# Four graph layers with layernorms on eight Trainium2 cores: first layernorm in units of two batches, graph products of the groups in turn, queries copied first

## The chip, the cores and the metric

The kernel runs on the eight NeuronCores of one Trainium2 chip. Each core takes 8 of the 64 batches and works alone; there is no traffic between cores. The metric is the device time in microseconds of the slowest core, the median of several executions. Each core has TensorE (PE; its weight loads are listed as PEld), VectorE (DVE), ScalarE (ACT), GpSimd (POOL) and SyncE (SP, which only issues transfers here), each with its own queue worked off in program order. They meet only at semaphores.

## The reference, cut to what matters

x is 64 x 128 nodes x 128 features, adj 128 x 128. Four layers follow one another, each `x = layernorm(x + layer(x))` over the features:

```python
# layer 0: attention over E = 256 edges with 4 heads
Xq, Xv = H @ W_lin.T, H @ W_val.T
e  = einsum(leaky_relu(Xq[src] + Xq[dst], 0.2), a) + log(adj[src, dst] + 1e-8)
ex = exp(e - segment_max(e)[src]); attn = ex / segment_sum(ex, src)[src]
y  = segment_sum(attn * Xv[dst], src) @ W_out.T
# layer 1
h = relu(adj @ (x @ Wg0 + bg0))
h = relu(adj @ (h @ Wg1 + bg1))
# then for p = 1..4 an LSTM over windows of p nodes replaces every p-th node of h
# layer 2: two graph convolutions; layer 3: causal attention with adj as added mask
```

## The kernel before

A core's 8 batches form two groups of four (`G = 2`, `GRP = 4`); one PSUM bank holds one group as 128 x 512 floats, and `bank(g, k)` is bank 4g + k. `tile(ap, b)` is the 128 columns of one batch, `one_half` 256 columns. Everything is straight-line code in one function `build`, with one block per engine; the order of the text is the order of that engine's queue, and every dependence is a written semaphore (`S["name"]`, counted up by `then_inc`, awaited by `wait_ge`). An f32 matmul shows as two records in the trace; operands stored as F32R take one pass, so products that must keep precision there are made from a high part (the F32R copy) and a low part (the remainder).

**Front.** SyncE issues idx, xT of group 0, the whole of `early` (`we`: wval, adj, adjT, wout, 256 KB), xT of group 1, then lb, rb, x0, the LSTM weights and `wl` (L306 to L318). TensorE warms up (L454), makes the queries of group 0 (L463), sorts the edges with permutation matmuls (L473 to L484), and then gathers q_hi and q_lo onto the edges (L501). ScalarE first takes log_adj from adj (L825), then q_hi (L829), then copies of the sorted rows. GpSimd builds the one-hot rows and the causal mask from adj (L371).

**End of layer 0.** TensorE gathers the values to the edges (L551), transposes the exponentials (L565), sums them per source (L574), writes the residual input x0 as f32 into bank 1 of each group (L556), and aggregates wv per source (L586), one group after the other. VectorE divides (L1072, attT L1073) and multiplies into wv, one instruction per group and edge half (L1077). ScalarE copies y_s (L877), TensorE projects it back on top of x0 (L442 through `project`), and then issues six fill matmuls (L454). Before it takes the statistics VectorE prepares the small rows of layer 1: one_rows, gate_bias, rb_lo, rb_rows, rs_hi, rs_lo, rs_rows, rs_plain (L1085 to L1100), which fold the biases and adj's row sums into the products.

**First layernorm.** Per group of four batches: `bn_stats` and `bn_aggr` on VectorE (`moments_of`, L1116 and L1119), Ln and Exp on ScalarE (`inverse_root`, L884 and L887), then x1, of group 0 on VectorE (L1123), of group 1 on ScalarE (L893, with a shift from VectorE, L1128).

**Layer 1's graph products.** Spread over adjT (ax1), weights wg0, relu (h1), spread over adjT_plain (ah1), weights wg1 (L613), relu into h_all; each step is done for both groups before the next one starts. The copies are ScalarE's but for ax1 of group 0 and h_all of group 1. The LSTM units follow (`UNITS`, `products` at L623, gate tanh L908, cell L1151, new h L1169), then layers 2 and 3, which the change leaves as they are but for semaphore counts.

Of the kernel before, what the change touches and what calls it, by code (L numbers as in the profile page):

```python
# [33 lines left out]
KEEP_WARM = 6  # L34
# [11 lines left out]
def build(nc, B, E, HEADS, SKIPS, xt, xn, idx, w_q, early, late, lstm_w, lbias, row_bias, const, out):  # L46
# [16 lines left out]
    with ctx:  # L63
# [10 lines left out]
        def sb_early(name, shape, dt=F32):  # L74
# [6 lines left out]
        x0 = sb("x0", [P, B, P])  # L81
        idx_i = sb("idx_i", [P, E + 2 * EC], I32)
        wq = sb("wq", [P, P])
        we = sb("we", [P, 4 * P])
        wval, adj, adjT, wout = (we[:, k * P:(k + 1) * P] for k in range(4))
# [87 lines left out]
            for n, at in zip(later, places + [None] * len(later))]  # L173
# [15 lines left out]
        names = ("warm_ok s_idx s_wq s_early s_late s_x0 s_rows s_const s_lb swide_ok rbhi_ok u_ok x2w_ok "  # L189
# [3 lines left out]
                 "x1_ok ax1_mm ax1_ok ax1v_ok h2v_ok maskhi_ok masklo_ok h1_mm h1_ok ah1_mm ah1_ok h2_mm h2_ok rs_mm rs_ok rsrows_ok w3_mm w3_ok "  # L193
# [13 lines left out]
        def half_number(g, h):  # L207
            return 2 * g + h + 1
# [120 lines left out]
        def _(pool):  # L329
# [37 lines left out]
            pool.wait_ge(S["s_early"], 16)  # L367
# [16 lines left out]

            pool.wait_ge(S["maskhi_ok"], 1)
# [25 lines left out]
            def other_x3(g):  # L411
                pool.wait_ge(S["rstd_ok"], 4 + half_number(g, 1))
# [4 lines left out]
            def first_results(h):  # L417
                pool.wait_ge(S["rstd_ok"], 8 + half_number(0, h))
# [15 lines left out]
        def _(pe):  # L434
# [53 lines left out]
            def values(g):  # L488

                for b in range(GRP):  # L490
# [21 lines left out]
            pe.wait_ge(S["s_early"], 16)  # L512
# [42 lines left out]
            def residual_input(g):  # L555
                mm(bank(g, 1), ident[:], x0[:, g * GRP:(g + 1) * GRP, :].rearrange("p b n -> p (b n)"),  # L556
                   start=True, stop=False, skip_group_check=True)
# [21 lines left out]
            pe.wait_ge(S["s_x0"], 16)  # L579
            for g in range(G):  # L580
                residual_input(g)
            for g in range(G):
                pe.wait_ge(S["wv_ok"], g + 1)
                for b in range(GRP):
# [4 lines left out]
            for g in range(G):  # L589
                pe.wait_ge(S["y_ok"], g + 1)  # L590
                project(bank(g, 1), y_s[:, g, :], wout, start=False).then_inc(S["r1_mm"], 1)

            keep_warm(KEEP_WARM, bank(1, 2))
# [4 lines left out]


            for g in range(G):  # L600
                project(bank(g, 2), x1[:, g, :], adjT, ready=("x1_ok", "x1s_ok")[g]).then_inc(S["ax1_mm"], 1)
# [803 lines left out]
```

## Time and profile before

| | us |
|---|---|
| median of 3 runs | 114.56 (114.20 to 115.09) |
| the profiled execution | 114.39 |
| its span, slowest core (6) | 112.7 |
| spans of the other cores | 111.6 to 112.3 |
| busy on core 6: PE, DVE, ACT, POOL | 101.5, 69.3, 68.2, 23.7 |
| DMA | 4.93 MB, nearly all before 17 us |

The page and the views are of one execution, on the slowest core unless another is named. Times in a timeline are microseconds from the start of the span. An entry in square brackets is the idle time of that engine before the instruction and what ended it. "xN" after a group is the number of records, and its time is the busy time of them together, the pipeline's tail among it, so that groups on one engine overlap a little. The chain of waits follows the work that ended last back from the end, at each step to what released it.

### The profile page before, as it was taken

The numbers are of one execution on the slowest core, as the hardware profiler recorded it, in microseconds if no ns is written. First come the engines' busy times: TensorE is split into PE (matmuls) and PEld (weight loads), VectorE is DVE, ScalarE is ACT, GpSimd is POOL, SyncE is SP. The second block draws the span as 40 slices with busy tenths as digits, with TensorE's granted clock in tenths as the row PEclk, the third lists the DMA queues.
The fourth block names the chain that finished last, engine by engine and source line by source line (L and its number), as shares of the span: only waits on it lengthen the run. The fifth ranks groups of instructions, "written<-read, shape, count | busy, mean of one in ns | idle before, by whom it ended". The sixth has DMA issues, their size and how long they took to land.

```text
span 112.7 us, 1894 instructions; the slowest of 8 cores (111.6 to 112.7 us)
## 1 busy us (share of the span) xinstructions
PE 101.5 (90%) x662; PEld 84.4 (75%) x662; DVE 69.3 (61%) x244; ACT 68.2 (61%) x189; POOL 23.7 (21%) x52
## 2 busy tenths in 40 slices
PE   6998998999899999899989998999979999999700
PEld 2377876598599346689979997999968999989600
DVE  0672984999920225446375748566785667978970
ACT  3017988022656889468676876877567263486751
POOL 6747500100000006600000000000065305050460
PEclk9999999999999999999999999999999999999996
DMA  2999991000000000000000000000000000000004
GB/s 66 151 300 309 311 344 45 0 3 0 0 0 6 0 3 3 0 0 0 0 0 6 0 0 0 0 0 6 0 0 0 3 0 0 6 0 3 0 0 186
DMA packets 2314, 4.93 MB, mean 44 GB/s; under 512 B 512, under 2 KB 896, under 8 KB 2304
## 3 DMA queue, kind: packets, MB, share of 16 engines
q1 hardware_dynamic: 2016, 4.74, 14.2%
q8 instruction: 5, 0.08, 0.3%
q10 hardware_dynamic: 288, 0.07, 0.3%
q14 instruction: 5, 0.04, 0.1%
HBM read 4.28 MB, written 0.52 MB: 43 GB/s over the span
## 4 chain that ended last, share of the span: by engine, by line
PE 57%; DVE 20%; ACT 11%; DMA 5%; issue 2%; SPq 1%; ACTq 0%; DVEq 0%
PE ps L623 22%; PE ps L442 5%; DMA we<-early 5%; ACT gate_t L908 4%; DVE wv L1077 2%; PE ps L501 2%; DVE stats L1116 2%; ACT tanh_c L917 2%; PE ps L648 2%; PE ps L613 2%; PE ps L691 2%; PE ps L704 2%; PE ps L732 2%; PE ps L681 2%; PE ps L699 2%
## 5 line engine op out<-in xcount | busy, mean ns | idle before, releaser
L908 ACT ACTIVATE gate_t<-ps,gate_bias 128x128 f32<-128x128 f32 (+3 forms) x72 | 25.3, 421 | 4.6 <-PE ps L623 4.0
L623 PE MATMUL ps<-hid,lw 128*128 128x128 f32 (+2 forms) x96 | 15.2, 307 | 0.5 <-DVE hid L1169 0.4
L623 PEld LDWEIGHTS ps<-hid,lw 128*128 128x128 f32 x96 | 13.4, 191 | 1.5 <-DVE hid L1169 1.1
L623 PE MATMUL ps<-h_all,lw 128*128 128x256 f32 (+1 forms) x40 | 11.9, 450 | 0.0
L623 PEld LDWEIGHTS ps<-h_all,lw 128*128 128x128 f32 x40 | 7.5, 188 | 4.5 <-issue 3.3
L917 ACT ACTIVATE tanh_c<-gate_t 128x128 f32<-128x128 f32 (+2 forms) x18 | 6.2, 344 | 7.2 <-DVE gate_t L1159 6.3
L623 PE MATMUL ps<-h_quads,lw 128*128 128x128 f32 x60 | 7.9, 278 | 0.5 <-DVE h_quads L1169 0.5
L404 POOL TENSOR_TENSOR rstd<-var_eps,mhalf 128x4 f32<-128x4 f32 x1 | 1.0, 1040 | 34.1 <-DVE var_eps L1200 34.1
L884 ACT ACTIVATE log_var<-moments,ln_eps 128x2 f32<-128x2 f32 (+1 forms) x12 | 3.5, 293 | 7.6 <-DVE moments L1210 5.0
L623 PEld LDWEIGHTS ps<-h_quads,lw 128*128 128x128 f32 x60 | 7.2, 192 | 0.9 <-DVE h_quads L1169 0.9
L623 PE MATMUL ps<-h_thirds,lw 128*128 128x168 f32 x44 | 7.2, 311 | 0.4 <-DVE h_thirds L1169 0.4
L1154 DVE SCALAR_TENSOR_TENSOR input_gated<-gate_t 128x128 f32<-128x128 f32 (+2 forms) x12 | 3.9, 327 | 5.6 <-ACT gate_t L908 5.6
L623 PEld LDWEIGHTS ps<-h_thirds,lw 128*128 128x128 f32 x44 | 6.7, 188 | 0.7 <-issue 0.6
L454 PE MATMUL ps<-warm 128*128 128x512 bf16 x18 | 6.0, 500 | 1.1 <-DVE warm L1006 1.1
L1169 DVE SCALAR_TENSOR_TENSOR hid<-gate_t,tanh_c 128x128 f32<-128x128 f32 (+2 forms) x12 | 3.9, 328 | 4.9 <-ACT tanh_c L917 4.9
L393 POOL COPY h_thirds<-h_all 128x168 f32<-128x168 f32 x2 | 1.2, 614 | 23.6 <-DVE h_all L1169 23.6
L1151 DVE SCALAR_TENSOR_TENSOR gate_t<-gate_t 128x512 f32<-128x512 f32 (+3 forms) x8 | 3.7, 456 | 3.4 <-ACT gate_t L908 3.3
L454 PEld LDWEIGHTS ps<-warm 128*128 128x128 bf16 x18 | 2.1, 123 | 4.1 <-issue 2.4
L1123 DVE TENSOR_SCALAR x<-ps,moments,rstd 128x128 f32<-128x128 f32 x12 | 4.2, 402 | 1.6 <-ACT rstd L887 1.6
L414 POOL TENSOR_SCALAR x<-u_s,moments,rstd 128x128 f32<-128x128 f32 x4 | 3.1, 792 | 8.5 <-ACT rstd L887 8.5
L1143 DVE TENSOR_SCALAR h_all<-ps 128x512 f32<-128x512 f32 x1 | 0.7, 692 | 6.1 <-PE ps L613 6.1
L877 ACT ACTIVATE y_s<-ps 128x512 f32<-128x512 f32 x2 | 1.2, 598 | 5.3 <-PE ps L586 5.3
(212 smaller groups left out, 240.8 us busy)
## 6 DMA issues: line engine op xcount, KB each, us to landing
lw<-lstm_w SPq DMA_DIRECT2D x3, 512.0 KB, 11.0
wl<-late SPq DMA_DIRECT2D x1, 704.0 KB, 10.2
xT<-xt SPq DMA_DIRECT2D x2, 256.0 KB, 5.2
x<-xn SPq DMA_DIRECT2D x1, 512.0 KB, 7.5
out<-o_s SPq DMA_DIRECT2D x2, 256.0 KB, 2.3
we<-early SPq DMA_DIRECT2D x1, 256.0 KB, 6.1
lw<-lstm_w SPq DMA_DIRECT2D x1, 256.0 KB, 7.8
rb<-row_bias SPq DMA_DIRECT2D x1, 192.0 KB, 6.0
```

What stands on the lines that cost most here:

```text
L414: nc.gpsimd.tensor_scalar(tile(x3[:, g, :], b), tile(u_s[:, g, :], b), moments[:, 2, g, b, 0:1], rstd[:, 2, g, b:b + 1], ALU.subtract, ALU ...
L442: m = mm(tile(dst, b), tile(src_s, b), w, start=start, stop=True, skip_group_check=not start)
L454: mm(at, warm[:], per_group_row(warm[:]), start=True, stop=True)
L501: m = mm(bank(g, 2 + half)[:, b * E:(b + 1) * E], part[:, g * GRP + 2 * half + b, :], endsT, start=part is q_hi and b == 0, stop=part is q ...
L623: m = mm(gate_at(k, g, q), lw[:, mat, q, :], h, start=opens and opens_bank(k, q), stop=True, skip_group_check=True)
L884: activation(log_var[:, j, g, of], moments[:, j, g, of, 1], ACT.Ln, bias=ln_eps[:, 0:1] if j == 2 else ln_eps[:, 1:2]).then_inc(S["root_ok ...
L908: m = activation(gate_out(k, g, q), gate_at(k, g, q), ACT.Tanh, scale=0.5 if p == 1 else 0.25, bias=gate_bias[:, p - 1, q:q + 1])
L917: activation(tanh_of(k, g), cell_of(k, g), ACT.Tanh, scale=0.5).then_inc(S["l_tanh"], 1)
L1123: return v.tensor_scalar(tile(dst, b), src(b), moments[:, j, g, b, 0:1], rstd[:, j, g, b:b + 1], ALU.subtract, ALU.mult)
L1151: v.scalar_tensor_tensor(out=cell, in0=i, scalar=1.0, in1=gg, op0=ALU.add, op1=ALU.mult).then_inc(S["l_cell"], 1)
L1154: v.scalar_tensor_tensor(out=input_gated[:, g, 0:w], in0=i, scalar=1.0, in1=gg, op0=ALU.add, op1=ALU.mult)
L1169: return v.scalar_tensor_tensor(out=out, in0=one, scalar=1.0, in1=other, op0=ALU.add, op1=ALU.mult)
```

## The change

- `early` is stored as adj, wval, adjT, wout. adj is a transfer of its own (64 KB, semaphore s_adj) between the two halves of xT; the other 192 KB follow. ScalarE copies q_hi of group 0 before log_adj.
- x0 is split: ScalarE makes x0_hi of both groups, VectorE x0_lo of group 0 (ahead of its wait for the totals), GpSimd x0_lo of group 1. The residual input becomes two F32R matmuls of 256 columns per half group, in banks 1 and 2.
- wv is multiplied, aggregated and projected back by halves (two batches). y_s is copied whole for group 0, by halves for group 1. The six fill matmuls go.
- rb_lo and rs_lo move to GpSimd, rs_hi to ScalarE, one_rows and gate_bias on VectorE behind the graph copies. VectorE waits for GpSimd (rowlow_ok) ahead of rb_rows.
- The first layernorm is done in four units of two batches on VectorE, with a root each on ScalarE. ScalarE normalises only the last unit.
- The graph products of the two groups take turns; h1 of both groups and ax1, ah1 of group 1 are copied by VectorE, ax1 and ah1 of group 0 by ScalarE. The last product of group 1 is issued between the first and second gate of the first LSTM unit. The table of the tanh is loaded ahead of the ah1 copy.

The core of the diff, in which renamed counts of semaphores are left out:

```diff
@@ sync
                 if g == 0:
-                    sp.dma_start(we[:], early).then_inc(S["s_early"], 16)
+                    sp.dma_start(we[:, 0:P], early[:, 0:P]).then_inc(S["s_adj"], 16)
+            sp.dma_start(we[:, P:], early[:, P:]).then_inc(S["s_early"], 16)
@@ gpsimd
+            pool.wait_ge(S["x0hi_ok"], 2)
+            nc.gpsimd.tensor_tensor(x0_lo[:, batches(1), :], x0[:, batches(1), :], x0_hi[:, batches(1), :],
+                                    ALU.subtract).then_inc(S["x0lo1_ok"], 1)
+            pool.wait_ge(S["s_const"], 16)
+            pool.wait_ge(S["rbhi_ok"], 1)
+            done(nc.gpsimd.tensor_tensor(rb_lo[:], rb[:], rb_hi[:], ALU.subtract))
+            nc.gpsimd.tensor_scalar(rb_lo[:], rb_lo[:], m_lo2, None, ALU.mult)
+            done(nc.gpsimd.tensor_tensor(rs_lo[:], rs_s[:], rs_hi[:], ALU.subtract))
+            nc.gpsimd.tensor_scalar(rs_lo[:], rs_lo[:], m_lo1, None, ALU.mult).then_inc(S["rowlow_ok"], 1)
             pool.wait_ge(S["maskhi_ok"], 1)
             nc.gpsimd.tensor_tensor(mask_lo[:], mask[:], mask_hi[:], ALU.subtract).then_inc(S["masklo_ok"], 1)
@@ tensor
+            residual_input(0, 0)
+            residual_input(1, 0)
+            aggregate(0, 0)
+            aggregate(0, 1)
+            residual_input(0, 1)
+            aggregate(1, 0)
+            pe.wait_ge(S["y_ok"], 1)
+            project_back(0, 0)
+            project_back(0, 1)
+            pe.wait_ge(S["y_ok"], 2)
+            aggregate(1, 1)
+            residual_input(1, 1)
+            project_back(1, 0)
+            pe.wait_ge(S["y_ok"], 3)
+            project_back(1, 1)
...
+            first_spread(0, 0, "x1_ok", 1)
+            first_spread(0, 1, "x1_ok", 3)
+            second_bias(0)
+            first_spread(1, 0, "x1_ok", 5)
+            first_weights(0)
+            first_spread(1, 1, "x1s_ok", 1)
+            second_bias(1)
+            second_spread(0)
+            first_weights(1)
+            second_weights(0)
+            second_spread(1)
...
+                if (k, g) == UNITS[0]:
+                    products(k, g, 0, nodes(k, g), 0, True, True, (SLOT_I,))
+                    second_weights(1)
+                    products(k, g, 0, nodes(k, g), 0, True, True, (SLOT_G, SLOT_O))
+                    continue
@@ scalar
             high_queries(0)
+            act.wait_ge(S["ones_ok"], 1)
+            act.wait_ge(S["s_adj"], 16)
+            activation(log_adj[:], adj, ACT.Ln, bias=eps_col[:]).then_inc(S["logadj_ok"], 1)
...
-            copy(rs_s[:], ps[:, 4, 0:P]).then_inc(S["rs_ok"], 1)
+            copy(rs_s[:], ps[:, 4, 0:P])
+            copy(rs_hi[:], ps[:, 4, 0:P]).then_inc(S["rs_ok"], 1)
+            act.wait_ge(S["s_x0"], 16)
+            for g in range(G):
+                copy(x0_hi[:, batches(g), :], x0[:, batches(g), :]).then_inc(S["x0hi_ok"], 1)
...
+            first_root(1)
+            act.wait_ge(S["y_mm"], 4)
+            copy(y_s[:, 1, HALF:BANK], bank(1, 0)[:, HALF:BANK]).then_inc(S["y_ok"], 1)
+            first_root(2)
+            first_root(3)
+            act.wait_ge(S["ax1_mm"], 2)
+            copy(ax1[:, 0, :], bank(0, 0)).then_inc(S["ax1_ok"], 1)
+            first_root(4)
@@ vector
+            dve.wait_ge(S["x0hi_ok"], 1)
+            v.tensor_tensor(x0_lo[:, batches(0), :], x0[:, batches(0), :], x0_hi[:, batches(0), :],
+                            ALU.subtract).then_inc(S["x0lo0_ok"], 1)
             dve.wait_ge(S["total_mm"], 1)
...
+            dve.wait_ge(S["rowlow_ok"], 1)
             v.scalar_tensor_tensor(out=rb_rows[:], in0=rb_hi[:], scalar=m_hi2, in1=rb_lo[:], op0=ALU.mult, op1=ALU.add)
...
+            x1_moments(0, 0)
+            x1_moments(0, 1)
+            new_x1(0, 0)
+            x1_moments(1, 0)
+            new_x1(0, 1)
+            x1_moments(1, 1)
+            new_x1(1, 0)
+            dve.wait_ge(S["rstd_ok"], 4)
+            minus_mean(0, 1, x1_shift[:, 2:GRP], slice(2, GRP)).then_inc(S["x1shift_ok"], 1)
+            dve.wait_ge(S["h1_mm"], 1)
+            v.tensor_scalar(h1[:, 0, :], bank(0, 3), 0.0, None, ALU.max).then_inc(S["h1v_ok"], 1)
+            dve.wait_ge(S["ax1_mm"], 4)
+            v.tensor_copy(ax1[:, 1, :], bank(1, 0)).then_inc(S["ax1_ok"], 1)
```

In the new functions, `residual_input(g, half)` waits for that group's x0_lo and issues the x0_hi and the x0_lo matmul of the half; `aggregate(g, half)` waits for that half of wv; `project_back(g, half)` is two matmuls with wout; `first_spread(g, half, ...)` is two with adjT, each waiting for its own x1 tile; `first_weights`, `second_spread` and `second_weights` are a group's products with wg0, adjT_plain and wg1. `x1_moments(g, h)` is the statistics of one half, `new_x1(g, h)` its two normalised tiles.

## Rows read from the trace of the kernel before

**Rows 1.** The cores: us from first to last instruction, granted clock.
```profile
core 5: 112.1 us, clock 0.992
core 6: 112.7 us, clock 0.991
```

**Rows 2.** Chain of waits, core 6: start us, us, what.
```profile
7.90 0.40 ACT log_adj L825
...
8.92 0.70 PE ps L501 x4
...
18.23 0.47 PE ps L551 x2
...
22.23 1.29 DVE wv L1077 x2
...
29.77 1.60 PE ps L442 x8
...
38.16 2.71 PE ps L623 x6
```

**Rows 3.** Timeline, TensorE, core 0, front: start, us, instructions, [idle before].
```profile
7.72 0.39 PE L484 MATMUL ps<-end_oh,perm 128*128 128x128 bf16 x4
7.91 0.72 PE L501 MATMUL ps<-endsT,q_hi 128*128 128x256 f32 x4
```

**Rows 4.** Timeline, TensorE, core 6, front.
```profile
7.83 0.39 PE L484 MATMUL ps<-end_oh,perm 128*128 128x128 bf16 x4
```

**Rows 5.** Timeline, VectorE, core 6, 19 to 30 us.
```profile
19.80 0.36 DVE L1072 RECIPROCAL inv_total<-ps 128x32 f32<-128x32 f32 x1 [1.30 <-PE ps L574]
20.19 0.19 DVE L1073 TENSOR_TENSOR attT<-ex_t,inv_total 128x32 f32<-128x32 f32 x1
...
24.96 0.62 DVE L1093 SCALAR_TENSOR_TENSOR rb_rows<-rb_hi,cst,rb_lo 128x384 fp32r<-128x384 f32 x1
...
26.66 0.44 DVE L1100 SCALAR_TENSOR_TENSOR rs_plain<-rs_hi,cst,rs_lo 128x128 fp32r<-128x128 f32 x1
26.94 0.87 DVE L1116 BATCH_NORM_STATS2 stats<-ps 128x6 f32<-128x128 f32 x4
...
29.33 0.70 DVE L1123 TENSOR_SCALAR x<-ps,moments,rstd 128x128 f32<-128x128 f32 x2
```

**Rows 6.** Timeline, TensorE, core 6, 20 to 28 us.
```profile
20.08 1.88 PE L556 MATMUL ps<-x,ident 128*128 128x512 f32 x4
21.80 3.83 PE L586 MATMUL ps<-by_src,wv 128*128 128x128 f32 x32
25.46 2.01 PE L442 MATMUL ps<-we,y_s 128*128 128x128 f32 x16
```

**Rows 7.** Timeline, TensorE, core 7, front.
```profile
8.61 1.16 PE L463 MATMUL ps<-wq,xT 128*128 128x128 f32 x8 [0.34 <-DMA xT<-xt]
```

**Rows 8.** Timeline, VectorE, core 5, at attT.
```profile
19.38 0.37 DVE L1073 TENSOR_TENSOR attT<-ex_t,inv_total 128x32 f32<-128x32 f32 x1
```

**Rows 9.** Timeline, ScalarE, core 6, 17 to 32 us.
```profile
17.73 0.51 ACT L866 CAST rb_hi<-rb 128x384 fp32r<-128x384 f32 x1
...
23.85 0.60 ACT L877 ACTIVATE y_s<-ps 128x512 f32<-128x512 f32 x1 [4.09 <-PE ps L586]
...
28.26 0.30 ACT L884 ACTIVATE log_var<-moments,ln_eps 128x4 f32<-128x4 f32 x1 [2.00 <-DVE moments L1119]
...
30.21 1.50 ACT L893 ACTIVATE x<-ps,x_shift,rstd 128x128 f32<-128x128 f32 x4 [0.23 <-DVE x_shift L1128]
```

**Rows 10.** GpSimd's groups, core 6: xcount | busy us, mean ns.
```profile
L380 POOL TENSOR_SCALAR reset<-step 128x255 f32<-128x255 f32 x1 | 0.9, 878 | 0.1
L382 POOL TENSOR_TENSOR log_pick<-log_row,dst_src 128x256 f32<-128x256 f32 x1 | 0.7, 730 | 1.0 <-ACT log_row L853 1.0
```

**Rows 11.** Timeline, GpSimd, core 5, at mask_lo.
```profile
19.25 0.45 POOL L386 TENSOR_TENSOR mask_lo<-mask,mask_hi 128x128 fp32r<-128x128 f32 x1 [6.34 <-ACT mask_hi L871]
```

**Rows 12.** Core 2, last 17 us: stretch, length, busy by engine, granted clock.
```profile
95.00:112.00 17.00, 10.32 (x80) 9.25 (x77) 11.80 (x53) 9.23 (x38) 4.72 (x6) 0.87 0.09 32
```

More of the change, by code:

```diff
@@ L33 @@
 WARM_UP = 12
-KEEP_WARM = 6
 STRIP = 32
@@ L81, in build @@
         x0 = sb("x0", [P, B, P])
+        x0_hi, x0_lo = sb("x0_hi", [P, B, P], F32R), sb("x0_lo", [P, B, P], F32R)
         idx_i = sb("idx_i", [P, E + 2 * EC], I32)
@@ L84, in build @@
         we = sb("we", [P, 4 * P])
-        wval, adj, adjT, wout = (we[:, k * P:(k + 1) * P] for k in range(4))
+        adj, wval, adjT, wout = (we[:, k * P:(k + 1) * P] for k in range(4))
         wl = sb("wl", [P, 11 * P])
@@ L578, in _, with aggregate @@
             at_targets(1, 1)
[L579 to L584, printed above, removed]
+            def aggregate(g, half):
+                pe.wait_ge(S["wv_ok"], 2 * g + half + 1)
+                for b in (2 * half, 2 * half + 1):
                     for c in range(EC):
@@ L588, in _, with project_back @@
                 m.then_inc(S["y_mm"], 1)
[L589 to L593, printed above, removed]
+            def project_back(g, half):
+                for b in range(2):
+                    m = mm(tile(bank(g, 1 + half), b), tile(y_s[:, g, :], 2 * half + b), wout, start=False, stop=True,
+                           skip_group_check=True)
+                m.then_inc(S["r1_mm"], 1)
+            residual_input(0, 0)
[13 more added lines that the diff above has]
+            project_back(1, 1)
             pe.wait_ge(S["rsrows_ok"], 1)
@@ L822, in _ @@
             load_set("natural_log")
-            act.wait_ge(S["ones_ok"], 1)
-            act.wait_ge(S["s_early"], 16)
-            activation(log_adj[:], adj, ACT.Ln, bias=eps_col[:]).then_inc(S["logadj_ok"], 1)
             def high_queries(g):
@@ L860, in _ @@
             high_values(1)
+            act.wait_ge(S["ident_ok"], 1)
+            copy(ident_r[:], ident[:])
             act.wait_ge(S["diff_ok"], 1)
@@ L869, in _ @@
             act.wait_ge(S["mask_ok"], 4)
[L870 removed]
             copy(mask_hi[:], mask[:]).then_inc(S["maskhi_ok"], 1)
[L873 to L879 removed]
+            for n, g, lo, hi in ((2, 0, 0, BANK), (3, 1, 0, HALF)):
+                act.wait_ge(S["y_mm"], n)
+                copy(y_s[:, g, lo:hi], bank(g, 0)[:, lo:hi]).then_inc(S["y_ok"], 1)
             def inverse_root(j, g, n, of=slice(0, GRP)):
@@ L1140, in _, with stats_of, collect @@
-            dve.wait_ge(S["ax1_mm"], 1)
-            v.tensor_copy(ax1[:, 0, :], bank(0, 2)).then_inc(S["ax1v_ok"], 1)
+            def stats_of(j, g, h, src):
+                for b in range(2 * h, 2 * h + 2):
+                    m = v.bn_stats(stats[:, j, g, b, :], src(b))
+                return m
+            def collect(j, g, h, after):
+                dve.wait_ge(S["own_dve"], after)
+                for b in range(2 * h, 2 * h + 2):
+                    m = v.bn_aggr(moments[:, j, g, b, :], stats[:, j, g, b, :])
+                m.then_inc(S["mv_ok"], 1)
@@ new lines, in marked, with r1_tile, x1_moments, new_x1 @@
+            def marked(ins):
+                own[0] += 1
+                ins.then_inc(S["own_dve"], 1)
+                return own[0]
+            def r1_tile(g):
+                return lambda b: tile(bank(g, 1 + b // 2), b % 2)
+            def x1_moments(g, h):
+                dve.wait_ge(S["r1_mm"], half_number(g, h))
+                collect(0, g, h, marked(stats_of(0, g, h, r1_tile(g))))
+            def new_x1(g, h):
+                dve.wait_ge(S["rstd_ok"], half_number(g, h))
+                for b in range(2 * h, 2 * h + 2):
+                    normalise_tile(0, g, b, r1_tile(g), x1[:, g, :]).then_inc(S["x1_ok"], 1)
```

145 lines of the change are left out of this document (61 added, 84 removed).

## The prediction

> **What bounds the kernel now.** I read the spans of all cores first, then the chain of waits of the slowest core, then the timelines of each engine over the stretch that the change touches, and other cores' timelines beside it. Core 6 ends last, at 112.7, core 5 0.6 earlier [rows 1]. In the chain the reader is to see three pieces. At the front ScalarE takes log_adj first, which waits for `early` to land at about 7.85, and only then the copy q_hi; TensorE needs q_hi for L501, which starts at 8.92 [rows 2]. TensorE's own earlier work is issued by about 8.05, since on core 0, where nothing is late, L501 starts at 7.91, 0.19 after the L484 group does [rows 3]; on core 6 that group starts at 7.83 [rows 4]. Next, from the totals at 19.80 to the first x1 tile at 29.7, the chain is VectorE alone: reciprocals and wv until 23.52, row preparations until 26.94, statistics of both groups, one normalised tile [rows 2, 5]. TensorE's own work for that stretch, aggregation and projection back, ends by 27.5 [rows 6]. Last, from 29.77 to 40.87 the chain is TensorE without a pause (the products of L442, L613 and the first gates of L623), and the recurrent stage follows [rows 2].
>
> **Front.** q_hi no longer stands behind log_adj, and adj comes as a quarter of the bytes. q_hi can start as soon as the queries are done, which stand in TensorE's queue ahead of the sorting matmuls that L484 closes, so L501 is bound by TensorE's own queue: 7.83 + 0.19 = 8.02 against 8.92, a gain of 0.9 on core 6 [rows 2, 3, 4]. The whole kernel ends with its slowest core, and the others bound this gain. Core 7 has q_hi in time but waits 0.34 for the second half of xT [rows 7]; that transfer now has 192 KB less ahead of it, so this wait should go as well. Core 5 is 0.81 ahead of core 6 at attT (19.38 against 20.19 [rows 5, 8]) and has a span of 112.1 all the same [rows 1]. It gains almost nothing here, so after this edit the slowest core is at about 112.0 and the span gains 112.7 - 112.0 = 0.7. Both ends: 0 (a transfer stays late) and 0.9. The queue of SyncE issues one transfer more, so lb, rb, x0 and the weights go out about 0.4 to 0.5 later; x0 is first read at 20.08 and nothing waits for it [rows 6]. The rest of `early` is first read behind both groups' edge products in TensorE's queue.
>
> **Weighted values and residual input.** wv is made by halves: eight VectorE instructions of 256 columns for four of 512, where a pair of 512 takes 1.29 [rows 2]. I bound the extra fixed cost of each by 0 and 0.15 and take 0.07, so 0.3 more in all; wv ends at 23.8 instead of 23.52, but its four parts are ready at 21.2, 21.9, 23.1 and 23.8. The residual input was four f32 instructions of 512 columns, 1.88 together [rows 6]; as hi and lo parts in the fast format it is eight matmuls of 256 columns, of which L551 does 1024 columns in 0.47 [rows 2], so 2048 in 0.94. I take 0.25 for each half of a group. Half of it runs before wv is there, the rest between aggregations where TensorE waits anyway. The hi copies of x0, two of about 0.6, fall into ScalarE's wait of 4.09 before y_s [rows 9]. The lo subtraction of group 0, 0.7 on VectorE, falls into its wait of 1.30 for the totals before 19.80 [rows 5].
>
> **VectorE's row work.** Gone from between wv and the statistics are one_rows, gate_bias, rb_lo twice, rs_hi and rs_lo twice, to ScalarE, GpSimd or a later place. The stretch from 23.52 to 26.94 is 3.42. Left are rb_rows, rs_rows and rs_plain: 0.62 for the first, and from its start to the first statistics about 1.1, since rs_plain starts 0.28 before the statistics do [rows 5]. So the statistics could start at 23.8 + 1.1 = 24.9. The first half of r1 must be there: aggregation of a half is a quarter of 3.83 (0.93), so half 0 runs 21.2 to 22.1, half 1 to 23.05, the copy y_s takes 0.60 to 23.75 [rows 6, 9] while the first half of group 1 runs (23.3 to 24.2); projecting back a half is a quarter of 2.01 (0.5), so r1 is there at 24.7. It fits.
>
> **Layernorm in units of two.** Eight batches of statistics and collection ran from 26.94 to 29.33, 0.60 for two; one more seam makes it 0.66. Two normalised tiles take 0.65 to 0.70 [rows 5]. ScalarE's root is two steps of at most 0.30 [rows 9]. In turn on VectorE: unit 1 to 25.55, unit 2 to 26.2, tiles of unit 1 to 26.85, unit 3 to 27.5, tiles of unit 2 to 28.1, unit 4 to 28.8, tiles of unit 3 to 29.45. TensorE aggregates the last half from 25.15 to 26.1, projects group 1 back by 27.3, then has the bias rows (0.45, again 1024 columns) and from 27.75 the first spread, group 0 of which is done by 28.7, where it began at 29.77 before. The tile pair of unit 3 is waited for until 29.45.
>
> **Graph products in turn.** From there I laid out the queue with 0.92 for a product of one group, half of 2.01 without its tail [rows 6], and 0.9 for a gate or a second weight, a third of 2.71 [rows 2]: first_weights(0) 29.75 to 30.65 (its ax1 copy is done at 29.35), last spread to 31.15 (ScalarE's two tiles, 0.37 each [rows 9], are done at 30.9), bias 31.35, second_spread(0) 31.45 to 32.4 behind VectorE's relu of 0.7, first_weights(1) to 33.3, second_weights(0) to 34.2, second_spread(1) to 35.1, the first gate to 36.0, second_weights(1) to 36.9, two gates to 38.7. Each copy of 0.6 to 0.7 lies under the other group's product of 0.9. The same three gates ended at 38.16 + 2.71 = 40.87 before [rows 2]. Gain 2.2. From there the queue of units is unchanged, and ScalarE's first gates were bound by these products too, so the 2.2 stays to the end. The table load, moved ahead of ah1, has 30.9 to 32.4 for itself.
>
> **What the moved work costs.** GpSimd now does x0_lo of group 1, rb_lo twice, rs_lo twice, then mask_lo. ScalarE starts rb_hi at 17.73 [rows 9] and will do rs_hi and the two x0_hi in its place, about 1.4, so GpSimd starts at 19.1. It shows 0.45 and 0.730 for a subtraction or product of 128 and 256 columns, 0.878 for a scalar product of 255 [rows 10, 11]. Carried on by their slopes, 0.9 to 1.3 + 0.8 to 1.0 + 1.2 to 1.6 + 0.5 + 0.5 to 0.6 = 3.9 to 5.0, so rowlow_ok comes at 23.1 to 24.2, where VectorE wants it at 23.8: 0 to 0.4 lost. More comes from a collision. On core 5 attT on VectorE took 0.37 while GpSimd's mask_lo ran from 19.25 to 19.70, where core 6's takes 0.19 [rows 5, 8, 11]: it ended 0.05 after mask_lo did. attT reads two SBUF operands, and so do x0_lo and rb_rows. Now GpSimd is busy without a pause from 19.1 to 24, so attT at 20.19 and at 22.1 starts inside an instruction of about 1 us, and rb_rows can start inside mask_lo (0.45). The lower end is 0 (each starts at a seam), the upper end the rest of an instruction each time, about 0.9 + 1.2 + 0.4 = 2.5. I take 0.8, a third of the upper end, as neither the seam nor the worst place is likely three times. VectorE is the bound here, so it counts in full. The Trainium skill, SBUF — State Buffer, section Who interferes with whom, states that a VectorE instruction with two SBUF inputs and a GpSimd instruction that reads SBUF exclude each other, and the second to issue blocks until the first ends. By that rule the loss is the whole rest of the instruction each time, up to 2.5, and the time up to 114.0; core 5's row agrees with the rule, and which share of 2.5 it brings hangs on the starts.
>
> **The sum.** Gain 0.7 + 2.2, loss 0.8: 2.1. The profiled execution took 114.39 (span 112.7 and 1.7 around it); 114.39 - 2.1 = 112.3. The median of the runs, 114.56, is 0.17 higher, less than their own spread, and I leave it out.
>
> **Rivals.** First, the collision costs nothing (the instructions meet at seams, rowlow_ok is early): 114.39 - 2.9 = 111.5. For it speaks that core 6's attT took 0.19; against it that one GpSimd instruction ran in that stretch before, and five will; chance 0.20. Second, GpSimd becomes the bound: attT is blocked for most of an instruction twice, the rows come late by the upper sum, and mask_lo blocks rb_rows; 1.8 lost in place of 0.8: 113.3. For it speaks that the estimate of GpSimd's end is within 0.4 of VectorE's need; against it that the instructions blocking attT also finish meanwhile; chance 0.18. Third, the front does not act because xT or adj is no earlier: 113.0; core 7's wait is the row for it, chance 0.05. Fourth, slower than before: the clock. The six fill matmuls go. Core 2 shows a mean granted clock of 0.87 over its last 17 us, where TensorE was busy for 10.32 of them [rows 12], so the lower level of 1.2 GHz occurs where TensorE pauses. If the lower level came in the graph products, t us of it would lose t / 2: it decides from 2 x 2.1 = 4.2 us on, and 7 us give 115.8. By my layout TensorE is busy for about 6.6 of the 7.1 us from 20.2 to 27.3 and nearly always after, so this has a chance of 0.04. That the change does nothing is not a case: VectorE's 2.3 us of row work lie on the chain in the open.
>
> **Chances and range.** The forecast, with 0.3 to 1.3 lost, 111.8 to 112.8, has 0.50. With the first and second rival the range is 111.2 to 113.6; a little of each tail is left out, with the fourth. One per cent is 1.15 us, about what a measurement of this kernel can tell from no change, so faster means below 113.4: 0.50 + 0.20 + 0.05 + two thirds of 0.18 = 0.87; the same 0.09 (the rest of the second, and small mishaps); slower 0.04.
>
> **What the profile will show.** Front right: ScalarE's q_hi before log_adj, and L501's first group without a wait on any core. VectorE right: about 1.1 from the end of wv to the first statistics, the first x1 tile near 25.7 to 26.5 after the front's gain. Collision: attT longer than 0.19, rb_rows late behind rowlow_ok. Graph right: L442 and second_weights without gaps over 0.1, the first three gates done about 2.2 less the collision earlier relative to the totals. It would be wrong if the waits between units of two cost more than the 0.05 to 0.1 that I gave them, if the granted clock falls below 1 before the last stage, or if the slowest core is set by a late transfer elsewhere.

## The result, and the profile after

| | before | changed |
|---|---|---|
| median of the runs | 114.66 us (4 runs) | 113.16 us (113.08 to 113.22, 4 runs) |
| ratio, 95% interval | | 0.9875 [0.9852, 0.9898] |
| profiled execution | 114.39 us, span 112.7, core 6 last | 113.22 us, span 111.5, core 1 last |
| totals (inv_total) to the first `hid` | 26.74 us | 25.67 us |
| first `hid` to the end | 66.1 to 66.5 us | 66.1 to 66.4 us |

The kernel is faster by 1.2 to 1.5 us, a little over one per cent. The forecast said 112.3, 0.9 too low; the range, 111.2 to 113.6, holds the result. The last two rows, taken on every core as the distance between two instructions of VectorE, show where it came from: 1.07 us between the totals and the first LSTM state, the same on all cores within 0.05 (before, core 5 with its longer attT had 26.91), and nothing behind it. The rest is the front, and 0.07 just ahead of the totals: the reciprocal starts 1.16 after the first matmul of the totals before and 1.09 after it now, on every core, and no run shows why. Executions in which some cores are slowed, one each of e1, e2, e3 and e8 (126.5, 115.56, 116.13 and 126.69 us), are left out of the medians and ratios below.

The last and the first core to end (compare [rows 1]); between them lie 0.7 us, where before the cores ended from 111.6 to 112.7:

```profile
core 1: 111.5 us, clock 0.990
core 4: 110.8 us, clock 0.986
```

The chain of waits of core 1 in the changed kernel (compare [rows 2]): start us, us, what.

```profile
1.11 5.30 PE ps L464 x12
...
19.28 0.91 issue
20.20 1.02 POOL rb_lo L391
21.31 1.24 POOL rb_lo L392
23.08 0.61 POOL rs_lo L394
23.72 0.80 DVE rb_rows L1149
...
31.14 0.70 DVE h L1222
31.88 2.05 PE ps L452 x16
...
37.78 1.73 PE ps L669 x4
```

Three things are new. The chain begins with the warm-up matmuls and then TensorE's own queue; log_adj and the transfer of `early` are gone from it. From 20.20 to 23.72 it runs over GpSimd's rows. And in the graph products, where before TensorE alone stood, there is one hand-off over VectorE (h, L1222).

VectorE of core 1 (compare [rows 5, 8]): start, duration, instruction, [idle before].

```profile
19.51 0.36 DVE L1135 RECIPROCAL inv_total<-ps 128x32 f32<-128x32 f32 x1 [0.41 <-PE ps L587]
19.90 0.39 DVE L1136 TENSOR_TENSOR attT<-ex_t,inv_total 128x32 f32<-128x32 f32 x1
20.32 1.41 DVE L1142 TENSOR_TENSOR wv<-ps,attT 128x256 f32<-128x256 f32 x4
...
22.04 0.19 DVE L1136 TENSOR_TENSOR attT<-ex_t,inv_total 128x32 f32<-128x32 f32 x1
22.27 1.42 DVE L1142 TENSOR_TENSOR wv<-ps,attT 128x256 f32<-128x256 f32 x4
23.72 0.80 DVE L1149 SCALAR_TENSOR_TENSOR rb_rows<-rb_hi,cst,rb_lo 128x384 fp32r<-128x384 f32 x1
...
24.99 0.46 DVE L1185 BATCH_NORM_STATS2 stats<-ps 128x6 f32<-128x128 f32 x2
...
28.96 0.70 DVE L1175 TENSOR_SCALAR x<-ps,moments,rstd 128x128 f32<-128x128 f32 x2
```

GpSimd of core 1 beside it:

```profile
18.90 1.34 POOL L387 TENSOR_TENSOR x_lo<-x,x_hi 128x512 fp32r<-128x512 f32 x1 [5.41 <-ACT x_hi L921]
20.20 1.01 POOL L391 TENSOR_TENSOR rb_lo<-rb,rb_hi 128x384 f32<-128x384 f32 x1
21.31 1.24 POOL L392 TENSOR_SCALAR rb_lo<-rb_lo,cst 128x384 f32<-128x384 f32 x1
...
23.65 0.46 POOL L396 TENSOR_TENSOR mask_lo<-mask,mask_hi 128x128 fp32r<-128x128 f32 x1
```

The statistics begin 5.48 after the totals' reciprocal (24.99 - 19.51), where it was 7.14 before (26.94 - 19.80, [rows 5]). The first attT took 0.39 instead of 0.19 and ended at 20.29, 0.05 after GpSimd's x_lo did; rb_rows took 0.80 instead of 0.62 and started when mask_lo had 0.39 still to run. The second attT took 0.19 in the middle of GpSimd's tensor_scalar (21.31 to 22.55). So the collision lengthened VectorE by 0.20 + 0.18 = 0.38, on all eight cores alike. Besides, rs_lo on GpSimd ends at 23.68, so that rb_rows starts 1.45 after the second half of wv does; with earlier rows (e5 below) that distance is 1.33, so the rows are 0.12 late.

TensorE of core 1 from the last x1 tiles on:

```profile
29.40 0.81 PE L630 MATMUL ps<-we,x 128*128 128x128 f32 x4 [0.25 <-DVE x L1175]
30.04 1.06 PE L452 MATMUL ps<-wl,ax 128*128 128x128 f32 x8
30.93 0.61 PE L630 MATMUL ps<-we,x 128*128 128x128 f32 x4
31.30 0.48 PE L634 MATMUL ps<-rs_plain,rb_rows 128*128 128x512 f32 x1
31.88 1.16 PE L452 MATMUL ps<-wl,h 128*128 128x128 f32 x8
32.88 1.06 PE L452 MATMUL ps<-wl,ax 128*128 128x128 f32 x8
33.77 1.07 PE L647 MATMUL ps<-ah,wl 128*128 128x512 f32 x2
34.72 1.16 PE L452 MATMUL ps<-wl,h 128*128 128x128 f32 x8
35.71 1.02 PE L669 MATMUL ps<-h_all,lw 128*128 128x512 f32 x2
36.66 1.12 PE L647 MATMUL ps<-ah,wl 128*128 128x512 f32 x2
```

Two gates follow at 37.62 and end at 37.78 + 1.73 = 39.51. From the start of the statistics that is 14.52; the layout of the prediction has 38.7 - 24.9 = 13.8. Starts are the thing to read here, since the durations overlap: second_spread(0) (31.88) starts 6.89 after the statistics where the layout has 6.55, and the seven starts behind it are 0.89 to 1.00 apart where the layout has 0.9 to 0.95. The bias product before it starts at 31.30 and was given 0.22 in the layout (half of the 0.45 for two), so up to 0.36 of the 0.58 between their starts is a wait for the relu h.

The same distance before was 40.87 - 26.94 = 13.93 [rows 2, 5]. So the statistics begin 1.66 earlier against the totals (7.14 - 5.48), but the three gates end only 1.07 earlier (40.87 - 19.80 = 21.07 against 39.51 - 19.51 = 20.00): 0.59 is given back between the two. What the change gained is VectorE's shorter way to the statistics; the part from the statistics on is longer than before. It now begins 2.3 before TensorE is done with projecting back (26.18 + 1.14 = 27.32), where it was 0.5 before (25.46 + 2.01 = 27.47 [rows 6]).

### The profile page after: what moved, and what is told of

Its sections match the earlier page's. It is cut to its first block, busy times and chain, and to the rows that moved or that the text cites. A ratio compares the mean times of both kernels' runs of the same rounds, so it can differ in the third digit from the quotient of the medians.

```text
span 111.5 us, 1907 instructions; the slowest of 8 cores (110.8 to 111.5 us)
## 1 busy us (share of the span) xinstructions
PE 100.7 (90%) x660; PEld 84.7 (76%) x660; DVE 71.5 (64%) x249; ACT 67.9 (61%) x192; POOL 28.5 (26%) x57
## 4 chain that ended last, share of the span: by engine, by line
PE 61%; DVE 17%; ACT 13%; POOL 3%; issue 3%; ACTq 0%; DVEq 0%
PE ps L669 21%; ACT gate_t L968 5%; PE ps L464 5%; PE ps L452 4%; DVE stats L1185 2%; PE ps L512 2%; ACT tanh_c L977 2%; PE ps L694 2%; PE ps L473 2%; PE ps L647 2%; PE ps L742 2%; PE ps L783 2%; PE ps L755 2%; PE ps L732 2%; PE ps L750 2%
## 5 line engine op out<-in xcount | busy, mean ns | idle before, releaser
L936 ACT ACTIVATE log_var<-moments,ln_eps 128x2 f32<-128x2 f32 x14 | 4.1, 294 | 6.8 <-DVE moments L1191 6.8
L464 PE MATMUL ps<-warm 128*128 128x512 bf16 x12 | 5.3, 632 | 1.1 <-DVE warm L1066 1.1
L1175 DVE TENSOR_SCALAR x<-ps,moments,rstd 128x128 f32<-128x128 f32 x14 | 4.9, 400 | 1.6 <-ACT rstd L939 1.6
L464 PEld LDWEIGHTS ps<-warm 128*128 128x128 bf16 x12 | 1.6, 144 | 3.9 <-issue 2.8
L596 PE MATMUL ps<-by_src,wv 128*128 128x128 f32 x32 | 4.2, 278 | 0.3 <-DVE wv L1142 0.3
L877 ACT CAST q_hi<-ps 128x512 fp32r<-128x512 f32 x2 | 1.2, 586 | 5.4 <-PE ps L473 5.4
```

What stands on the lines that cost most here:

```text
L464: mm(at, warm[:], per_group_row(warm[:]), start=True, stop=True)
L596: m = mm(tile(bank(g, 0), b), tile(wv[:, g, c, :], b), src_oh[:, c, :], start=c == 0, stop=c == EC - 1)
L936: activation(log_var[:, j, g, of], moments[:, j, g, of, 1], ACT.Ln, bias=ln_eps[:, 0:1] if j == 2 else ln_eps[:, 1:2]).then_inc(S["root_ok ...
L1175: return v.tensor_scalar(tile(dst, b), src(b), moments[:, j, g, b, 0:1], rstd[:, j, g, b:b + 1], ALU.subtract, ALU.mult)
```

## The experiments

They ran on three chips, e0 to e3, e4 to e7 and e8 to e11, and each is compared with the kernel before on its own chip, whose medians there were 114.27, 114.30 and 114.32. Times of runs on different chips are therefore compared by their ratios. "Stage" is the time from the totals to the first `hid`, in the profiled execution, the same on all cores within 0.03 unless told.

| run | median us | ratio to before, 95% | stage us |
|---|---|---|---|
| e0_changed | 113.09 | 0.9899 [0.9883, 0.9914] | 25.67 |
| e1_front_alone | 114.14 | 0.9990 [0.9978, 1.0003] | 26.74, four cores 26.83 to 26.88 |
| e2_front_undone | 113.26 | 0.9915 [0.9899, 0.9932] | 25.67 |
| e3_no_fill | 115.97 | 1.0149 [1.0134, 1.0165] | 26.73, three cores 28.1 to 28.4, one 26.82 |
| e4_warm_9 | 114.43 (all 11) | none; lowest run 112.65 | 25.67 |
| e5_rows_first | 113.08 | 0.9888 [0.9875, 0.9901] | 25.57 |
| e6_one_division | 113.11 | 0.9890 [0.9875, 0.9905] | 25.67 |
| e7_rows_and_division | 113.20 | 0.9899 [0.9886, 0.9911] | 25.80 |
| e8_by_step | 115.47 | 1.0095 [1.0078, 1.0112] | 28.02 |
| e9_h1_halves | 112.95 | 0.9877 [0.9863, 0.9890] | 25.44 |
| e10_rows_halves | 112.66 | 0.9856 [0.9841, 0.9870] | 25.34 |
| e11_rows_halves_warm11 | 112.50 | 0.9839 [0.9824, 0.9853] | 25.34 |

**The changed kernel again, beside the others.**

> The changed kernel again, as the reference for the runs beside it on the same chip. Its earlier ratio to the kernel before was 0.9875 (0.9852 to 0.9898); both theories expect the same here. The profile is read for one thing: whether the start of the first edge product (L512), which was between 8.09 and 8.80 over the cores, moves with the end of the warm-up matmuls from execution to execution (theory: yes, they end between 5.4 and 6.2) or stays (rival: it is fixed by the transfers).

It gains 1.2 here. Its queries start between 5.16 and 6.21, on one core after a wait of 0.50 for xT, and its first edge products between 7.66 and 8.62; the later a core's queries, the later its edge product, so the start moves from core to core and from execution to execution, as the theory said.

**The front: alone, and taken out.** e1 is the kernel before with only these edits, e2 the changed kernel without them.

```diff
-                    sp.dma_start(we[:], early).then_inc(S["s_early"], 16)
+                    sp.dma_start(we[:, 0:P], early[:, 0:P]).then_inc(S["s_adj"], 16)
+            sp.dma_start(we[:, P:], early[:, P:]).then_inc(S["s_early"], 16)
...
-            activation(log_adj[:], adj, ...)      # ahead of q_hi
+            activation(log_adj[:], adj, ...)      # behind high_queries(0)
```

> The kernel before with the front of the change alone: adj as its own transfer ahead of the second half of xT, q_hi copied before log_adj. The prediction's step says 0.7 us faster than before (ratio 0.994). Rival: TensorE's warm-up and its own queue bound the front in most executions, so that only 0.0 to 0.3 comes (ratio 0.997 to 1.000).

> The changed kernel with the front of before. Theory (front worth 0.7): 0.7 slower than the changed kernel run beside it. Rival (front worth little): within 0.3 of it.

e1 gains 0.13 against the kernel before (its ratio's interval holds 1), and e2 is 0.17 slower than e0 (their intervals overlap). So the front is worth 0.1 to 0.2, not told apart from nothing, where the prediction had 0.7. Why can be read at TensorE's queue of the changed kernel, core 5:

```profile
1.11 5.30 PE L464 MATMUL ps<-warm 128*128 128x512 bf16 x12 [1.11 <-DVE warm L1066]
6.21 1.15 PE L473 MATMUL ps<-wq,xT 128*128 128x128 f32 x8
...
8.28 0.39 PE L494 MATMUL ps<-end_oh,perm 128*128 128x128 bf16 x4
8.48 0.72 PE L512 MATMUL ps<-endsT,q_hi 128*128 128x256 f32 x4
```

L512 is no longer behind q_hi, it follows L494 by 0.20, but the queue itself is late: the twelve warm-ups take 5.10 up to the start of the queries at 6.21, 0.425 each, about twice the 0.23 to 0.24 from one product of 512 columns to the next at L561 (16.46, 16.70, 16.93). That is the lower of the two clock levels, read from the durations, as the column of the granted clock prints 1.00 here. Core 4's warm-ups let the queries start at 5.81, and core 6 of the kernel before began them at 5.58. Which cores have this changes from one profiled execution to the next. First edge products of the changed kernel start between 8.09 and 8.80, those of the kernel before between 7.55 and 8.92. Taking ScalarE's delay away uncovers TensorE's. Nor would earlier warm-ups alone be enough. On core 6 of the changed kernel they let the queries start at 5.41, and the sorting then waits for the one-hot rows, which GpSimd makes from idx, so that L512 starts at 8.50 all the same:

```profile
5.41 1.13 PE L473 MATMUL ps<-wq,xT 128*128 128x128 f32 x8
7.22 0.60 PE L483 MATMUL ps<-perm,end_oh 128*128 128x256 bf16 x4 [0.68 <-POOL end_oh L364]
```

(The four cores with a longer stage in e1 are those where mask_lo, in the order of before, fell on attT: 0.28 to 0.34 for it instead of 0.19. What attT is longer, the stage is longer.)

**Fewer fill and warm-up matmuls.** e3 is the kernel before without the six fill matmuls, e4 the changed kernel with nine warm-ups.

```diff
-            keep_warm(KEEP_WARM, bank(1, 2))
...
-WARM_UP = 12
+WARM_UP = 9
```

> The kernel before without its six fill matmuls (KEEP_WARM) and nothing else changed. Theory: they only fill TensorE's wait for VectorE, so the time is the same within 0.2 us and the granted clock stays 1.00 from 27 to 40 us. Rival (they hold the clock): the granted clock falls below 1.00 between 27 and 38 us and the kernel is slower by over 0.5 us.

> The changed kernel with 9 instead of 12 warm-up matmuls. Theory (the front is bound by the warm-up matmuls, which end at 6.2 on cores whose clock rises late, while xT is there at about 5.4): the first edge product starts up to 0.7 earlier on those cores and the kernel is 0.3 to 0.6 faster than the changed kernel (ratio to before 0.985 to 0.987). Rival (the clock then rises later still and the queries and sorting run at the lower level): no gain or up to 0.5 slower (0.990 to 0.994).

In the order of before the fill matmuls are needed. Stretches of e3 on core 1 and core 0: stretch, length, busy time of PE, PEld, DVE, ACT, POOL (instructions), granted clock, DMA share, GB/s.

```profile
27.00:30.00 3.00, 1.18 (x6) 0.62 (x5) 2.93 (x19) 1.27 (x5) 0.00 (x0) 1.00 0.00 0
30.00:33.00 3.00, 3.00 (x14) 2.83 (x14) 1.03 (x3) 1.24 (x4) 0.00 (x0) 0.53 0.00 0
33.00:36.00 3.00, 3.00 (x25) 2.91 (x24) 0.00 (x0) 1.60 (x3) 0.00 (x0) 0.90 0.00 0
```

```profile
30.00:33.00 3.00, 3.00 (x27) 2.92 (x26) 0.69 (x1) 1.63 (x4) 0.00 (x0) 1.00 0.00 0
```

On cores 1, 2 and 5 the pause of TensorE (on core 1 it waits 1.82 for the first x tile) between projection and first spread is followed by about 3 us near the lower level (14 matmuls in 3 us against 27), which costs 1.4 to 1.6 in the stage. The others keep the full clock, core 0 after the same wait of 1.82, so the pause alone does not decide it. The rival holds: the granted clock fell on three of eight cores, and the slowest core counts. The changed kernel drops the same fill and stays at 1.00 from 27 to 39 us on all eight cores; TensorE's longest waits there are the 0.25 before 29.40 and the one for the relu, at most 0.36 (core 1). Core 1, changed kernel:

```profile
27.00:30.00 3.00, 2.75 (x18) 2.24 (x18) 2.60 (x14) 1.48 (x5) 0.00 (x0) 1.00 0.00 0
30.00:33.00 3.00, 2.90 (x25) 2.58 (x25) 1.89 (x6) 2.09 (x3) 0.00 (x0) 1.00 0.00 0
```

With nine warm-ups most cores end at 110.1 to 111.1, but in 10 of 11 executions one or two end at 112.4 to 113.0. On core 4, one of these:

```profile
1.11 4.02 PE L464 MATMUL ps<-warm 128*128 128x512 bf16 x9 [1.11 <-DVE warm L1066]
5.82 2.04 PE L473 MATMUL ps<-wq,xT 128*128 128x128 f32 x8 [0.68 <-DMA xT<-xt]
```

TensorE idles 0.68 for xT and the queries then take 2.04, on core 0 1.05; its first edge product starts at 9.95 instead of 7.6 to 8.4. The stage is 25.67 on this core too, so all of the loss is in the front. Its granted clock prints 1.00 there too; that its queries and sorting ran at the lower level is read from their durations, and only in this execution. That the other nine executions lost their 2 us in the same way is likely, not shown. Both expectations missed: neither a gain of 0.3 to 0.6 nor a loss of at most 0.5 came, but 1.3 lost against e0. The warm-ups thus bound the front from both sides: twelve hold the queries of some cores up to 6.21, and nine leave a core slow in the queries and the sorting.

**The collision with GpSimd.** e5 lets GpSimd make the rows first, x0_lo after them; e6 has one reciprocal and one attT for both groups; e7 both.

```diff
+            copy(rb_hi[:], rb[:]).then_inc(S["rbhi_ok"], 1)      # ScalarE, ahead of exp
...
-            nc.gpsimd.tensor_tensor(x0_lo[:, batches(1), :], ...)   # ahead of the rows
+            nc.gpsimd.tensor_tensor(x0_lo[:, batches(1), :], ...)   # behind rs_lo
...
-            residual_input(1, 0)
             aggregate(0, 0)
             aggregate(0, 1)
             residual_input(0, 1)
             aggregate(1, 0)
+            residual_input(1, 0)
```

```diff
-                done(v.reciprocal(inv_total[:, g], totals[:, :, :, own_heads]))
+            done(v.reciprocal(inv_total[:], totals))
+            done(v.tensor_tensor(attT[:], ex_t[:], inv_total[:], ALU.mult))
```

> The changed kernel with GpSimd's row work first and its x0_lo after it; ScalarE's rb_hi ahead of the exponential, TensorE's residual input of group 1 after the third aggregation. Nothing is left out. Theory (GpSimd's x0_lo lengthens attT by 0.20 and its mask_lo lengthens rb_rows by 0.18, and rowlow_ok comes as late as wv): attT of group 0 at 0.19, rb_rows at 0.62, 0.3 to 0.4 from the totals to the recurrent stage less than the 25.66 of the changed kernel; ratio 0.9865. Rival (those lengthenings are hidden elsewhere): 25.6 to 25.7 as before, ratio 0.990.

> The changed kernel with one reciprocal and one attT for both groups in place of two each. It takes about 0.5 of VectorE's work off the way to wv. Theory (GpSimd's rowlow_ok at 23.69 is a second bound of the same length): wv ends 0.4 earlier and VectorE then waits for rowlow_ok that long; 0.0 to 0.1 gained, ratio 0.989 to 0.990. Rival (VectorE alone is the bound): 0.4 gained, ratio 0.9865.

> Both edits together: GpSimd's rows first, and one division. Theory: with rowlow_ok out of the way the division counts too, 0.38 + 0.45 = 0.8 less from the totals to the recurrent stage (24.8 against 25.66), ratio 0.983, as long as r1 of the first half is there; TensorE has it about 0.9 after the first wv, so part may be lost to it. Rival: no more than the better of the two alone.

VectorE of core 1 in e5:

```profile
18.73 0.91 DVE L1131 TENSOR_TENSOR x_lo<-x,x_hi 128x512 fp32r<-128x512 f32 x1 [0.32 <-ACT x_hi L924]
...
20.03 0.20 DVE L1137 TENSOR_TENSOR attT<-ex_t,inv_total 128x32 f32<-128x32 f32 x1
...
23.54 0.61 DVE L1150 SCALAR_TENSOR_TENSOR rb_rows<-rb_hi,cst,rb_lo 128x384 fp32r<-128x384 f32 x1
...
24.98 0.50 DVE L1186 BATCH_NORM_STATS2 stats<-ps 128x6 f32<-128x128 f32 x2 [0.20 <-PE ps L603]
```

The collision on attT and rb_rows is gone (0.20 and 0.61) and the rows are in time, together 0.50, but the statistics begin only 0.14 earlier against the totals (24.98 - 19.64 = 5.34 for 5.48), as they now wait for TensorE's r1, and the stage gains 0.10. So collision and late rows cost 0.50 in VectorE's queue, and taking them away in this form gives 0.1. There is a new collision ahead of the totals: VectorE's own x_lo takes 0.91, on all eight cores, where the changed kernel needs 0.69. It lies within GpSimd's tensor_scalar on rb_lo (18.51 to 19.75), so such an instruction can slow VectorE too, here without holding it to its end. It costs nothing, since the reciprocal still starts 1.09 after the first matmul of the totals. e6 shows the third bound: its wv ends earlier, and then

```profile
23.26 0.80 DVE L1149 SCALAR_TENSOR_TENSOR rb_rows<-rb_hi,cst,rb_lo 128x384 fp32r<-128x384 f32 x1 [0.61 <-POOL rs_lo L394]
```

VectorE waits 0.61 for GpSimd's rows, where the theory had 0.4, and nothing is won. In e7, with the rows early too, the statistics wait 0.82 for r1, because the one division makes the first quarter of wv later and with it TensorE's first aggregation; the stage is 0.13 longer than in the changed kernel, where the theory had it 0.8 shorter. At this point of the changed kernel VectorE, GpSimd's rows and TensorE's r1 are due within half a microsecond of one another.

**Turn-taking undone.** TensorE's graph products step by step for both groups, all else as changed.

```diff
             first_spread(0, 1, "x1_ok", 3)
-            second_bias(0)
             first_spread(1, 0, "x1_ok", 5)
-            first_weights(0)
             first_spread(1, 1, "x1s_ok", 1)
+            second_bias(0)
             second_bias(1)
-            second_spread(0)
+            first_weights(0)
             first_weights(1)
-            second_weights(0)
+            second_spread(0)
             second_spread(1)
+            second_weights(0)
+            second_weights(1)
```

> The changed kernel with TensorE's graph products in the order of before: each step for both groups, then the next step, and the units, halves and wider VectorE work left as changed. The stage from inv_total (19.5 us) to the first hid is 25.67 us in the changed kernel and 26.74 before, so the change gave 1.07 there. If turn-taking between the groups carries the graph stage's gain (theory A: two products of group 1 no longer stand between the hand-offs of group 0, each about 0.9 us), the stage grows by 0.7 to 1.3 and the run comes at 113.9 to 114.3, ratio about 0.998. If the statistics by units and the aggregation by halves alone carry it (theory B), the time stays within 0.2 of the changed kernel, 113.1 to 113.3.

It is slower than the kernel before, 28.02 in the stage. TensorE of core 1:

```profile
29.27 0.81 PE L630 MATMUL ps<-we,x 128*128 128x128 f32 x4 [0.49 <-DVE x L1171]
30.57 0.84 PE L630 MATMUL ps<-we,x 128*128 128x128 f32 x4 [0.49 <-ACT x L951]
...
31.71 1.05 PE L452 MATMUL ps<-wl,ax 128*128 128x128 f32 x8
34.15 1.16 PE L452 MATMUL ps<-wl,ax 128*128 128x128 f32 x8 [1.38 <-DVE ax L1220]
```

Theory A is right in direction and too small: the stage grows by 2.35, not 0.7 to 1.3. The waits of 0.49 for x1 tiles, which the bias and first_weights(0) filled, now lie open; the 1.38 is a wait of another kind: VectorE's queue still holds the relu of h1(0) ahead of the copy ax1(1), and in this order h1(0) is itself late. Were all of the 1.38 given back, the stage would be 26.64, the 26.74 of before. By that estimate, which is worked out and not run, statistics in units of two bring about nothing without turns. The run does not measure turn-taking by itself, as VectorE's queue was left in the order that fits the turns; and no run puts VectorE's row work back, so what its removal gave is read from the rows of before and after alone.

**The hand-off h1, and the best of both.** e9 cuts the relu of h1(0) in halves; e10 is e5 and e9 together, with residual_input(1, 0) behind the first projections; e11 is e10 with 11 warm-ups.

```diff
-            v.tensor_scalar(h1[:, 0, :], bank(0, 3), 0.0, None, ALU.max).then_inc(S["h1v_ok"], 1)
+            for lo in (0, HALF):
+                v.tensor_scalar(h1[:, 0, lo:lo + HALF], bank(0, 3)[:, lo:lo + HALF], 0.0, None,
+                                ALU.max).then_inc(S["h1v_ok"], 1)
```

> The changed kernel with group 0's h1 relu on VectorE cut in two halves of 256 columns, each released to the adjacency products by itself. In the profile of the changed kernel TensorE waits 0.36 us there for a relu of 0.69 us (L452 at 31.88). If that wait lies on the path to the first gates (theory A), the stage from inv_total to the first hid falls by 0.2 to 0.35, to about 25.4, and the time to 112.8. If group 1's x tiles and copies set the end of the stage (theory B: ax1 of group 1 on VectorE only gets later by the fixed cost of a second instruction, about 0.06), the time stays at 113.1 or rises by 0.05.

> The changed kernel with the rows made on GpSimd before x0_lo (as in e5_rows_first), the residual of group 1 issued behind the first project_back instead of ahead of it, and h1 in halves. In e5_rows_first VectorE's first statistics waited 0.20 us for TensorE's r1. With four matmuls less ahead of r1 (0.115 us each for 256 columns, two of them) the first statistics should come 0.2 to 0.3 earlier. Theory A (three separate waits, each on the path): 0.1 + 0.2 + 0.3 = 0.6 off, 112.5. Theory B (TensorE's own work from inv_total on is the bound, waits only move): 112.9 to 113.1.

> e10_rows_halves with 11 warm-up matmuls instead of 12. On the slowest cores the warm-ups end at 6.2 us at 0.427 each while xT has landed at about 5.4, so one fewer frees up to 0.43 us at the front. Theory A (the front of the slow cores is bound by the warm-ups, the clock is up anyway): 0.1 to 0.4 less than e10_rows_halves. Theory B (the one taken away lets the clock rise late on some core, as with 9): the same or more than e10_rows_halves, with a core that ends over 1 us later than the others.

TensorE of core 1 in e9:

```profile
30.78 0.47 PE L634 MATMUL ps<-rs_plain,rb_rows 128*128 128x512 f32 x1
31.09 1.16 PE L645 MATMUL ps<-wl,h 128*128 128x128 f32 x8
```

From bias to second_spread(0) it is 0.31 instead of 0.58, and the stage falls by 0.23: the wait lay on the path, theory A. e10 has a stage of 25.34, 0.33 less than changed, which is e5's 0.10 and e9's 0.23. The moved residual input adds nothing to that, though the statistics begin 5.09 after the totals (23.92 - 18.83) where e5 has 5.34: the second group's statistics then wait 0.16 for their r1. So it lies between the two theories. e11 has e10's stage, and a front in which no core starts its queries later than 6.03 (6.21 in e10); it leads e10 by 0.16, and their intervals overlap. By their ratios both are faster than the changed kernel e0, by about 0.5 and 0.7, and their intervals do not reach e0's (they do reach that of the first measurement, 0.9852 to 0.9898).

## Why the prediction was right and where it was off

- **Direction, range, place: right.** The change removes VectorE's row work from the chain, and behind the first `hid` nothing is lost. In part it was luck: two gains were put too high (by 0.5 to 0.6 and by 0.72), and a loss that was put too high (0.8 for 0.50) covered some of that.
- **Front: the term of 0.7 measured 0.1 to 0.2** (e1, e2). The wait for q_hi went, as told. The failed step is "after this edit the slowest core is at about 112.0": it took the fronts of the other cores in one profile as given. They are set by the latest of three: the end of the warm-ups (queries between 5.1 and 6.21, by core and execution), xT (a wait of 0.50 on core 5 of e0), and GpSimd's one-hot rows. So the first edge product starts at up to 8.80 with no wait for ScalarE at all, against 8.92 with it.
- **Wv by halves, rows, statistics: right.** Without a collision the statistics were to begin 5.1 after the totals; 5.48 less 0.38 and 0.12 is 4.98, and e10 shows 5.09. The halves of wv were to cost 0.3: from the first reciprocal to the end of wv it is 4.18 (23.69 - 19.51), less 0.20 for attT, against 3.72 before, so 0.26.
- **Collision and rows of GpSimd: 0.8 measured 0.50 in VectorE's queue** (0.20 + 0.18 + 0.12), and taking them away gives 0.1 (e5). The mechanism was right for one attT, held to the end of GpSimd's instruction; the other ran unhindered beside a tensor_scalar, so a third of the upper end was too much. The Trainium skill (SBUF — State Buffer, Who interferes with whom) has a VectorE instruction with two SBUF inputs contend with a GpSimd instruction that reads SBUF, for a port pair that one of them holds for itself. The first attT agrees (0.39, ending 0.05 after x_lo), the second does not (0.19, ending 0.32 before rb_lo did), nor does VectorE's x_lo in e5 (0.22 longer, with GpSimd's instruction running through it); rb_rows is between (0.18 longer, with 0.39 of mask_lo to run).
- **Graph products in turn: 2.2 was too large by 0.72.** 14.52 from the statistics to three gates, laid out as 13.8. Up to second_spread(0) it lost 0.34: the x1 tiles of unit 3 came 0.12 later, and the relu of h1 does not fit behind the last spread and the bias (e9 gives back 0.23). The other 0.38 is spread over the eight products behind it: 7.63 from 31.88 to 39.51, 0.95 each, where the layout had 7.25. The layout's 0.9 came from other stretches of the kernel before [rows 2, 6]. Why it is 0.95 is open: no idle time shows between them, e9 has the same 0.95 to 0.96, and e8, where both groups take each step together, has 0.97 and 0.96 too (35.14, 37.08, 38.99 on core 1), so it is not the turns. The layout had 13.8 from the statistics to the gates, 0.13 less than before; measured it is 0.59 more.
- **Middle in sum:** 2.2 - 0.72 - 0.50 + 0.12 (the layout's 5.1, which was 4.98) = 1.10, against 1.07 measured; with the front's 0.1 to 0.2 it is 1.2 to 1.3, and the medians moved by 1.2 (e0) and 1.5.
- **Rivals.** The first (no collision, 111.5) is refuted twice: there was a collision, and e5, without the part of it that lay behind the totals, gives 0.1 less and not 0.8. The second was half there: GpSimd's rows are on the chain (rs_lo ends at 23.68, rb_rows starts at 23.72), but rb_rows was 0.12 late, not 0.4, and 113.3 comes near the time only because other terms were off, which is luck; a longer wait for GpSimd's rows (0.61) shows in e6 alone. The third (the front does not act) has it nearly right with 113.0, for another reason: in the changed kernel's profile xT and adj are in time, the warm-ups and on core 6 the one-hot rows are not. The fourth did not come in the changed kernel, but e3 shows that the clock was the right thing to fear: the same removal in the order of before costs 1.7, by falling to the lower level on some cores, which is the mechanism that this rival names.

## What to carry to other kernels

When a chain is taken apart on one engine, leave a margin in the layout of the next engine's queue; here 0.05 apiece on eight products, whose cause is open, and the hand-offs around one relu took a third of the forecast gain of 2.2. Compare the stretch behind the shortened one with its old length as well: 1.66 won ahead of the statistics became 1.07 behind them. A wait that only the slowest core shows is worth what stands behind it on the other cores, in other executions too. And where three engines are due within half a microsecond, relieving one of them brings a tenth: the gains of e5 and e9 came from two different waits and added up, while e6 and e7 moved work past a bound and brought none.

## What was not expected of the hardware

- VectorE's attT of 128x32 took 0.39 (0.38 to 0.40) beside GpSimd's tensor_tensor and 0.19 beside its tensor_scalar, in one execution, on all eight cores. A larger VectorE instruction, x_lo of 128x512, took 0.91 instead of 0.69 beside the same tensor_scalar in e5.
- Six matmuls less, before a pause of TensorE, brought a granted clock of 0.53, 0.50 and 0.65 from 30 to 33 us on three of eight cores, behind the pause, with TensorE busy throughout in the records; the median rose by 1.7 us.
- With three warm-up matmuls less one or two cores of eight ended about 2 us late in 10 of 11 executions; in the one that was profiled it was the front, with queries that took 2.04 instead of 1.05. One less (e11 beside e10) cost nothing.
